# Scratch tiles with the summed index innermost, and one product for both tiles

**Trace summary.** One profiled execution on the slowest core, in us unless ns is written; L12 is line 12 of the kernel. 1 busy time (PEld: TensorE's weight loads), 2 busy tenths in 40 slices (PEclk: granted clock), 3 DMA queues, 4 the chain that ended last, 5 costly groups with the idle time before them and its releaser, 6 DMA issues.

```text
span 10942.2 us, 119040 instructions
## 1 busy us (share of the span) xinstructions
PE 6671.8 (61%) x20046; PEld 3859.1 (35%) x20046; DVE 8329.3 (76%) x41188; ACT 3855.3 (35%) x10954; POOL 8067.1 (74%) x8329
## 2 busy tenths in 40 slices
PE   4566666665666666666666666666666666666663
PEld 3333333333333333333333333333333333333331
DVE  6777787787777777877877778778777777787784
ACT  1333333333333333333333333333333333333332
POOL 2777777777777777777777777777777777777777
PEclk7777777777777777777777777777777777777776
DMA  1333333333333333333333333333333333333333
GB/s 39 102 103 102 103 101 102 103 101 102 102 102 102 102 102 103 101 102 103 102 102 103 102 103 101 102 103 101 102 102 102 102 102 102 103 102 102 102 102 98
DMA packets 419437, 1098.56 MB, mean 100 GB/s; under 512 B 136161, under 2 KB 154210, under 8 KB 418914
## 3 DMA queue, kind: packets, MB, share of 16 engines
q0 software_dynamic: 397888, 1084.76, 34.7%
q1 hardware_dynamic: 21026, 9.45, 0.3%
HBM read 1085.28 MB, written 8.39 MB: 100 GB/s over the span
## 4 chain that ended last, share of the span: by engine, by line
POOL 46%; DVE 22%; issue 18%; PE 9%; DMA 2%; DVEq 2%; ACT 1%; POOLq 0%; SPq 0%; ACTq 0%; PEldq 0%
POOL ring L383 45%; DVE half_i L1069 5%; DVE half_s L1064 3%; PE ps_mix L596 3%; DVE ring L1140 2%; DMA ring<-table,x_index 2%; DVE best_p L1095 1%; DVE expert L1108 1%; POOL emb_rows L370 1%; PE ps_wide L477 1%; DVE masked_v L1104 1%; DVEq L833 1%; PE ps_wide L444 1%; DVE best_s L1089 1%; PE ps_pair L571 1%
## 5 line engine op out<-in xcount | busy, mean ns | idle before, releaser
L383 POOL DMA_INDIRECT ring<-table,x_index x8192 | 7939.0, 969 | 2722.0 <-issue 2462.5
L596 PE MATMUL ps_mix<-ring,cst 128*128 128x512 f32 x4096 | 2425.4, 751 | 801.4 <-ACT ring L751 801.4
L1140 DVE SCALAR_TENSOR_TENSOR ring<-ring,x_expert 128x128 f32<-128x128 f32 x8192 | 1838.2, 287 | 1149.0 <-DMA ring<-table,x_index 1144.3
L751 ACT ACTIVATE ring<-ring,value 128x128 f32<-128x128 f32 x8192 | 2452.7, 388 | 559.2 <-DVE value L1147 559.2
L596 PEld LDWEIGHTS ps_mix<-ring,cst 128*128 128x128 f32 x4096 | 983.9, 249 | 2039.2 <-issue 1151.6
L438 PE MATMUL ps_tr<-cst,xhat 128*128 128x128 f32 x512 | 155.3, 400 | 1430.8 <-DVE xhat L905 1430.8
L518 PE MATMUL ps_wide<-masked_v,weights 128*128 128x272 f32 x4096 | 1006.3, 400 | 27.6 <-DVE picked L1012 23.6
L518 PEld LDWEIGHTS ps_wide<-masked_v,weights 128*128 128x128 f32 x4096 | 760.8, 191 | 288.3 <-DVE picked L1012 117.9
L1140 DVE DVE_READ_ACCUMULATOR ring<-ring,x_expert 128x1 f32 x8192 | 668.2, 82 | 0.0
L438 PEld LDWEIGHTS ps_tr<-cst,xhat 128*128 128x128 f32 x512 | 70.7, 186 | 1560.8 <-DVE xhat L905 1537.2
L1016 DVE TENSOR_REDUCE hashed<-picked 128x136 f32<-128x544 f32 x512 | 548.1, 1071 | 46.7
(11 more groups left out here) (208 smaller groups left out, 10719.8 us busy)
## 6 DMA issues: line engine op xcount, KB each, us to landing
ring<-table,x_index POOLq DMA_INDIRECT x8192, 2.9
out<-out_rows SPq DMA_DIRECT2D x128, 64.0 KB
emb_rows<-emb,ids_now POOLq DMA_INDIRECT x128, 3.4
w_sb<-w POOLq DMA_DIRECT2D x2, 512.0 KB, 6.2
ring<-wq POOLq DMA_DIRECT2D x1, 512.0 KB, 8.3
ring<-keysT POOLq DMA_DIRECT2D x1, 512.0 KB, 9.0
ring<-wblk SPq DMA_DIRECT2D x1, 256.0 KB
cst<-consts SPq DMA_DIRECT2D x1, 174.5 KB
```

Source lines behind the costliest of these rows:

```text
L383: pool.indirect_dma_start(out=ring[:, g % RING, s, :, :].rearrange("p a d -> p (a d)"), out_offset=None, in_=table, in_offset=bass.Indirec ...
L596: mm = pe.matmul(ps_mix[:, :, :], ident, ring[:, g % RING, 4 * n:4 * n + 4, 1, :], start=(first and n == 0), stop=(g % (GROUPS // TILES) = ...
L751: ins = act.activation(ring[:, g % RING, s, 1, :], ring[:, g % RING, s, 1, :], ACT.Copy, scale=value[:, g % RING, s:s + 1])
L1140: ins = dve.scalar_tensor_tensor(row, row, 1.0, x_expert[:, t, :], ALU.mult, ALU.mult, accum_out=dot[:, g % 2, s:s + 1])
```

**Starting point.**

| what | value |
|---|---|
| time, median of 3 runs | 10930.07 us (10919.92 to 10944.01) |
| the profiled execution: span | 10942.2 us |
| VectorE busy | 8329.3 us (76%), 41188 instructions |
| GpSimd busy | 8067.1 us (74%); between two gathers it shows 0.30 us as "issue" |
| TensorE busy | 6671.8 us (61%) |
| chain that ended last | GpSimd 46%, VectorE 22%, issue 18%, TensorE 9%, DMA 2% |
| L383, the gathers | 8192, mean 969 ns |
| L1012, product in `pick` | 1024 of 272 elements, mean 432 ns |
| L1140, dot products | idle before them 1149.0 us, of which 1144.3 us until a gather landed |

**Computes.**

```python
# hashed attention: sort tokens by bucket, attend within a chunk and the one before it, mean over hashes
out = jnp.einsum('bhrcwu,bhrcud->bhrcwd', attn, vv).reshape(b, H, NHASH, s, DH)
out = jnp.take_along_axis(out, inv[..., None], axis=3).mean(axis=2)
...
# expert layer: best 8 of the 8 x 8 candidate pairs of each head
all_scores = (s[:, :, 0, :, None] + s[:, :, 1, None, :]).reshape(-1, H, K * K)
all_idx = (idx[:, :, 0, :, None] * E + idx[:, :, 1, None, :]).reshape(-1, H, K * K)
best_s, best_pos = jax.lax.top_k(all_scores, K)
indices = jnp.take_along_axis(all_idx, best_pos, axis=-1)
w_down = w_down_embed[indices]
w_up = w_up_embed[indices]
x = jnp.einsum('nd,nhkd->nhk', q_tok, w_down)
vals = jax.nn.gelu(x) * jax.nn.softmax(best_s, axis=-1)
out = jnp.einsum('nhk,nhkd->nd', vals, w_up)
```

**Change tried.** In `masked_v` and `picked` the hash-and-chunk index becomes the innermost one, in `hashed` the hash index, and in `hashed_n` likewise; so the sums in `pick` and `attention_mean` read neighbouring elements. The two products of `pick`, one for each tile, become one instruction. `choice`, the scratch of `mark`, gets the candidate innermost: `mark` still runs with the candidate as its outer index, so its product is written 20 elements apart, and `sum_numbers` reads neighbouring elements.

```diff
-        masked_v = sb("masked_v", [P, TILES, HEADS, HASHES * CHUNKS, VC])
+        masked_v = sb("masked_v", [P, TILES, HEADS, VC, HASHES * CHUNKS])
-        picked = sb("picked", [P, 2, TILES, HASHES * CHUNKS, VC])
-        hashed = sb("hashed", [P, HEADS, TILES, HASHES, VC])
+        picked = sb("picked", [P, 2, TILES, VC, HASHES * CHUNKS])
+        hashed = sb("hashed", [P, HEADS, TILES, VC, HASHES])
...
-        choice = masked_flat[:, 0:ROWS * CAND].rearrange("p (c n) -> p c n", c=CAND)
+        choice = masked_flat[:, 0:ROWS * CAND].rearrange("p (n c) -> p n c", c=CAND)
...
-                                                v_one[:, t, n, :].unsqueeze(2).to_broadcast([P, 4, HASHES * CHUNKS, VC]),
+                                                v_one[:, t, n, :].unsqueeze(3).to_broadcast([P, 4, VC, HASHES * CHUNKS]),
...
-                for t in range(TILES):
-                    ins = dve.tensor_tensor(picked[:, head % 2, t, :, :], pv_bank(head, t)[:, 0:MASKED].rearrange("p (c v) -> p c v", v=VC),
-                                            own[:, t, HASHES * head:HASHES * (head + 1), :].rearrange("p r c -> p (r c)").unsqueeze(2)
-                                            .to_broadcast([P, HASHES * CHUNKS, VC]), ALU.mult)
-                step(ins.then_inc(pv_taken.sem, 1))
-                dve.tensor_reduce(hashed[:, head, :, :, :].rearrange("p t r v -> p (t r) v"),
-                                  picked[:, head % 2, :, :, :].rearrange("p t (r c) v -> p (t r) v c", r=HASHES), AX_X, ALU.add)
+                by_chunk = (ps_wide[head % 2][:, :].rearrange("p (t x) -> p t x", t=TILES)[:, :, 0:MASKED]
+                            .rearrange("p t (v c) -> p t v c", v=VC))
+                step(dve.tensor_tensor(picked[:, head % 2, :, :, :], by_chunk,
+                                       own[:, :, HASHES * head:HASHES * (head + 1), :].rearrange("p t r c -> p t (r c)").unsqueeze(2)
+                                       .to_broadcast([P, TILES, VC, HASHES * CHUNKS]), ALU.mult).then_inc(pv_taken.sem, 1))
+                dve.tensor_reduce(hashed[:, head, :, :, :].rearrange("p t v r -> p (t v r)"),
+                                  picked[:, head % 2, :, :, :].rearrange("p t v (r c) -> p (t v r) c", r=HASHES), AX_X, ALU.add)
...
                 for t in range(TILES):
                     ins = dve.tensor_reduce(attended[:, t, :].rearrange("p (h d) -> p h d", h=HEADS),
-                                            hashed_n[:, :, :].rearrange("p (h t r) d -> p h t d r", t=TILES, r=HASHES)[:, :, t, :, :],
+                                            hashed_n[:, :, :, :].rearrange("p (h t) d r -> p h t d r", t=TILES)[:, :, t, :, :],
                                             AX_X, ALU.add)
...
-                step(dve.tensor_tensor(choice.rearrange("p c (n k) -> p c n k", k=TOPK), is_choice.rearrange("p c (n k) -> p c n k", k=TOPK),
+                step(dve.tensor_tensor(choice.rearrange("p (n k) c -> p c n k", k=TOPK), is_choice.rearrange("p c (n k) -> p c n k", k=TOPK),
                                        pair_i[:, n, :].rearrange("p n c -> p c n").unsqueeze(3).to_broadcast([P, CAND, HEADS, TOPK]), ALU.mult))
...
-                step(dve.tensor_reduce(expert[:, :], choice.rearrange("p c n -> p n c"), AX_X, ALU.add))
+                step(dve.tensor_reduce(expert[:, :], choice, AX_X, ALU.add))
```

More of the change, by code:

```diff
@@ L176, in build @@
         seen = sb("seen", [P, TILES, ORDERS, CHUNKS])
-        masked_v = sb("masked_v", [P, TILES, HEADS, HASHES * CHUNKS, VC])
+        masked_v = sb("masked_v", [P, TILES, HEADS, VC, HASHES * CHUNKS])
         weights = sb("weights", [P, HEADS, TILES, SEQ])
-        picked = sb("picked", [P, 2, TILES, HASHES * CHUNKS, VC])
-        hashed = sb("hashed", [P, HEADS, TILES, HASHES, VC])
+        picked = sb("picked", [P, 2, TILES, VC, HASHES * CHUNKS])
+        hashed = sb("hashed", [P, HEADS, TILES, VC, HASHES])
         inv_sum = sb("inv_sum", [P, TILES * ORDERS])
-        hashed_n = picked[:, :, :, :, :].rearrange("p a t c v -> p (a t c v)")[:, 0:TILES * ORDERS * DH].rearrange("p (n d) -> p n d", d=DH)
+        hashed_n = (picked[:, :, :, :, :].rearrange("p a t v c -> p (a t v c)")[:, 0:TILES * ORDERS * DH]
+                    .rearrange("p (n d r) -> p n d r", d=DH, r=HASHES))
         attended = sb("attended", [P, TILES, P])
@@ L215, in build @@
         wblk_rows, wblk_scaled = (ring[:, n, 0:2, :, :].rearrange("p a b d -> p (a b) d") for n in (1, 2))
-        masked_flat = masked_v[:, :, :, :, :].rearrange("p t h c v -> p (t h c v)")
-        choice = masked_flat[:, 0:ROWS * CAND].rearrange("p (c n) -> p c n", c=CAND)
+        masked_flat = masked_v[:, :, :, :, :].rearrange("p t h v c -> p (t h v c)")
+        choice = masked_flat[:, 0:ROWS * CAND].rearrange("p (n c) -> p n c", c=CAND)
         is_choice = masked_flat[:, ROWS * CAND:ROWS * CAND * 3 // 2].bitcast(BF16).rearrange("p (c n) -> p c n", c=CAND)
@@ L518, in attend @@
                             mm = pe.matmul(pv_bank(head, t)[:, 0:MASKED], weights[:, head, kt, t * P:(t + 1) * P],
-                                           masked_v[:, kt, head, :, :].rearrange("p c v -> p (c v)"),
+                                           masked_v[:, kt, head, :, :].rearrange("p v c -> p (v c)"),
                                            start=(kt == 0), stop=(kt == TILES - 1))
@@ L1002, in chunks @@
                         ins = dve.tensor_tensor(masked_v[:, t, n, :, :],
-                                                v_one[:, t, n, :].unsqueeze(2).to_broadcast([P, 4, HASHES * CHUNKS, VC]),
+                                                v_one[:, t, n, :].unsqueeze(3).to_broadcast([P, 4, VC, HASHES * CHUNKS]),
                                                 seen[:, t, HASHES * 4 * four:HASHES * 4 * (four + 1), :].rearrange("p (h r) c -> p h (r c)", h=4)
-                                                .unsqueeze(3).to_broadcast([P, 4, HASHES * CHUNKS, VC]), ALU.mult)
+                                                .unsqueeze(2).to_broadcast([P, 4, VC, HASHES * CHUNKS]), ALU.mult)
                     ins.then_inc(masked_ready.sem, 1)
@@ L1016, in pick @@
-                dve.tensor_reduce(hashed[:, head, :, :, :].rearrange("p t r v -> p (t r) v"),
-                                  picked[:, head % 2, :, :, :].rearrange("p t (r c) v -> p (t r) v c", r=HASHES), AX_X, ALU.add)
-            def attention_mean(it):
[L1020 to L1023, removed]
+                by_chunk = (ps_wide[head % 2][:, :].rearrange("p (t x) -> p t x", t=TILES)[:, :, 0:MASKED]
+                            .rearrange("p t (v c) -> p t v c", v=VC))
@@ new lines, in attention_mean @@
+            def attention_mean(it):
+                every = hashed[:, :, :, :, :].rearrange("p h t v r -> p (h t) v r")
+                step(dve.reciprocal(inv_sum[:, :].rearrange("p (n r) -> p n r", r=HASHES), every[:, :, DH, :]))
+                step(dve.tensor_tensor(hashed_n[:, :, :, :], every[:, :, 0:DH, :],
+                                       inv_sum[:, :].rearrange("p (n r) -> p n r", r=HASHES).unsqueeze(2)
+                                       .to_broadcast([P, TILES * HEADS, DH, HASHES]), ALU.mult))
```

**Forecast.** GpSimd's back-to-back gathers set the pace; a faster VectorE could return at most 130 us. About 6 us lost over 63 sequences against some 5 us saved at the start gave 10,922 us, range 10,868 to 10,948.

**After the run.** Slower: a run takes 1.3% more time than it did.

The kernel with the change took 11,078.33 us (median; 11,069.47 to 11,084.30) against 10,934.07 us before (10,919.92 to 10,944.01): ratio 1.0132, 95% interval 1.0118 to 1.0147. It is slower, by 144 us, or 2.3 us for each of the 63 sequences that follow the first one.

The account below looks back on a forecast made before the run.

Parts of the forecast that it names:

- only what lies between the last gather of group 5 and the expert numbers counts: VectorE's path to GpSimd's wait: time saved earlier is waited away at that gather, 8.27 us in the sequence shown.
- the price of the separated writes: Product in `mark` (L1104), written 80 bytes apart: 0.69 ns an element, so 0.88 us more for 1280 elements.
- a faster sum against a slower product: VectorE's path to the numbers: L1108 gains 0.79 us, L1104 loses 0.88; about +0.1 us, 6 us over 63 sequences.
- the case forecast as the slow one: Separated writes cost twice the estimate: L1104 grows 1.76 us, the path about 0.97; about 10,985 us; chance of slower 0.12.
- The faster sum and the merged product of each attention head: L1016 and L1012 in `pick`: their savings are slack in the loop and pay once, before the first gather.
- The sum per head: L1016 in `pick`: falls from 1071 ns to about 645 ns at the rate of the contiguous sum L961.
- The start: Before the first gather: 8 x 0.43, some 3 to 5 us saved once, with the merged product.

**Why the prediction was wrong.**

The prediction was no change, 10,922 us with 10,868 to 10,948 as its range; the kernel took 11,078 us.

**The main cause.** `mark` multiplies marks of the chosen candidates by their expert numbers, 1280 elements for each of the two tiles of a sequence, and a sum then turns the products into expert numbers. The change writes these products with neighbours 80 bytes apart, and the instruction grew from 1496 to 2829 ns. With the scratch for these products alone put back into the old order, and every other part of the change kept, the kernel took 10,947 us: 131 of the 144 us hang on that one layout. The loss comes in two ways. The product of tile 1 runs while GpSimd gathers the next sequence's first rows, and a gather under it lasts until after its end (2.43 us instead of 0.95): with the new order for tile 1 alone the kernel took 11,026 us, 79 us more than with none. The product of tile 0 lies on VectorE's path to the numbers that GpSimd waits for: the new order for tile 0 alone gave 10,990 us, 43 us more. A gather is held up there too, but part of its delay comes out of the wait that follows.

**The step that failed outright: "only what lies between the last gather of group 5 and the expert numbers counts".** Group 5 is the sixth of the eight groups of gathers in a sequence. By this step GpSimd gathers back to back at a pace of its own and meets VectorE only where it waits for the expert numbers, so VectorE's work outside that stretch could cost or save nothing. But VectorE reaches GpSimd by a second way, and the trace shows no wait for it: the gather itself takes longer, after the usual 0.30 us of "issue". All the gathers together grew from 7939.0 to 8117.9 us though no instruction of GpSimd was changed, and 156 us of this lie in the two gathers a sequence that last until after the end of `mark`'s product. A product of 2.69 us added on VectorE where it had time to spare, with neighbouring elements only, cost 96 us; a sum of 2.68 us in its place cost nothing (10,931 us). Nor does every product do it: after the change 104 gathers began under the product per head, which has one operand in PSUM, and none took over 0.95 us, while all 214 that began under longer two-input instructions with both operands in SBUF were held up. It is thus neither VectorE's time nor scattered writes that hold up a gather, but a VectorE instruction that reads two operands from SBUF, if the gather begins while it runs. The profile before had the sign: the gathers' mean was 969 ns, while most in the timeline take 0.95 us, and the long ones (1.51, 1.26 us) lie under the comparison and the product of `mark`.

The Trainium skill, "SBUF — State Buffer", section "SBUF: two separate sides", says that VectorE and GpSimd share a pair of SBUF ports under an exclusive lock held for a whole instruction, and that a VectorE operation with two SBUF inputs takes it against a GpSimd operation that reads SBUF. The trace agrees: the gather that meets the two-operand product ends 0.66 us after it, and the one-operand sum holds up none. The products with one operand in PSUM agree too: none of 104 gathers was held up.

**The term that was too small: the price of the separated writes.** On VectorE's path to the expert numbers the prediction set a faster sum against a slower product. It took 0.69 ns an element from an instruction of 16 elements (187 against 176 ns) and expected 0.88 us. Measured are (2829 - 1496) / 1280 = 1.04 ns an element, 1.33 us. So on VectorE's path the two terms did not cancel: the sum fell by 0.83 us (2309 to 1482 ns; 0.79 was forecast), the product grew by 1.33, a net 0.50 us a sequence, some 32 us over 63 where 6 were forecast. An effect of 11 ns on 16 elements was too little to scale up eightyfold. Even the case forecast as the slow one, in which the product grows by 1.76 us, came to 10,985 us only, since it had the path and not the held-up gathers.

**What held.** The faster sum and the merged product of each attention head are slack, as forecast. The sum per head fell from 1071 to 720 ns (645 was forecast). With the scratch of `mark` alone in the old order VectorE was busy 252 us less than before the change, and the kernel was not faster (ratio 1.0012); its dot products waited 1334.1 us for gathers instead of 1144.3. The start did gain a little: the first gather starts at 199.5 us instead of 201.4 with the change, 1.9 us where 3 to 5 were forecast.

**What stays open.** The parts for tile 0 and tile 1 add up to 122 of the 131 us. For tile 0 alone the four runs spread over 33 us, so its 43 us are rough. Of the 178.9 us by which the gathers grew, 23 lie elsewhere than under `mark`'s product: VectorE instructions that the change left alone meet other gathers once their times shift. Differences near 0.1% (10,947 us without any extra instruction, 10,931 us with the extra sum) were not traced further. Writing the product in the old order of elements while the sum reads neighbours, by changing the loop order of `mark`, was not tried.

**What to carry to other kernels.**

A layout that makes a sum read neighbours can make an instruction ahead of it write them apart: price both ends, from an instruction of similar size. Where GpSimd issues gathers back to back, a long VectorE product or comparison with both operands in SBUF that runs beside them is not free even when VectorE has time to spare; look for gathers of more than the usual length and for what VectorE ran under them. The same delay costs less where GpSimd has to wait afterwards in any case.

**What the runs showed of the hardware.**

- Float32 elements that lie apart cost VectorE time here. Writes 80 bytes apart, in the product of `mark`: 1.04 ns an element more (1496 to 2829 ns for 1280 elements). Reads 256 bytes apart in a sum: (2309 - 1482) / 1280 = 0.65 ns more, and reads 68 bytes apart in the sum per head (1071 - 720) / 544 = 0.65 ns more. Distance and operation differ between the two, so they do not show that writes as such cost more than reads. The Trainium skill, "SBUF — State Buffer", section "Door 1: The DMA port swizzle", says that every access that moves to a new 16-byte line pays a penalty; the trace agrees in direction, with these sizes.
- One gather on GpSimd took 0.95 us beside sums of VectorE and 2.43 to 2.46 us beside products of 2.69 to 2.82 us; it ended 0.66 us after the product in the one case and 0.81 us (5121.25 to 5122.06) in the other.
- What began first went first. In the trace after the change 147 gathers began between 0.3 us before and 0.03 us after the start of such an instruction with both operands in SBUF, and none took over 0.95 us; all 227 that began 0.06 us or more after its start, and 0.3 us before its end, took 1.11 us or more.
